# A feature-crossing tower for 1024 rows: the first three pairs of blocks pass two layers by halves of their columns, with TensorE spreading the layer's rows in PSUM

### What is the reference?

```python
x0 = xk = e
for W in (W0, W1, W2):                       # (32, 32, 64), (32, 64, 64), (32, 64, 64)
    xk = relu(einsum('bmd,bhd,mhk->bkd', x0, xk, W))
    outs.append(sum(xk, axis=2))
z = concatenate(outs, axis=1)                # (1024, 192)
h = concatenate([z, dense_ctx], axis=1)      # (1024, 208)
h = maximum(h @ W_top1 + b_top1, 0)          # 512
h = maximum(h @ W_top2 + b_top2, 0)          # 256
return h @ W_top3                            # (1024, 1)
```

### Which lines change?

The first three pairs (0, 1 and 2) pass layers 1 and 2 by halves of the batch rows. A half now lies in 256 columns on both groups of 64 partitions, where it was 512 columns on one group; the order of columns in `x_scratch`, `squares`, `acc`, the dense input and the output follows. A half product takes two tiles of `xrep` at once (still 128x2048 elements), a set of a layer is eight of them, four for each half, and the half's `y[1]` is rectified and replicated while the other half's products are made. TensorE spreads the rows of layer 1 for pairs 0 to 2 into PSUM, for pairs 1 and 2 into the banks of `sums`; no transfer to `yrep1` is issued for them. The three pairs go one after the other (layer 1, layer 2 of the same pair); the order of the later pairs (a layer 1 ahead of the layer 2 before it) starts at pair 4. Pair 1 also passes layer 0 by halves. Further, the ids of pair 0 are loaded and offset apart from the rest, part of the warm-up matmuls is moved behind the first sums, and a pair's store to DRAM is two transfers a chunk, where it was one, from pair 3 on. The diff, cut to its core:

```diff
-AHEAD = 4
 REPLICATED = 16 * 4
-WARM_UP = 28
-ROUNDS = (PAIRS - 4) // SLOTS
+HALVED = 3
+SPREAD = 3
+WARM_UP, WARM_ON = 24, 8
+ROUNDS = (PAIRS - 8) // SLOTS
...
-        spread_half = [banks[:, 2 + 2 * c:4 + 2 * c, :] for c in range(2)]
-        spread_all = banks[:, 2:6, :].rearrange("p (c s) x -> p s c x", c=2)
+        def rows(p, c):
+            at = 2 + 2 * c if p == 0 else 4 + 2 * c
+            return banks[:, at:at + SS, :]
...
-            return 16 * p if isinstance(p, int) and p < 2 else 16 * p - 8
+            return 16 * p if isinstance(p, int) and p <= HALVED else 16 * p - 8
         def first2(p):
-            return 8 if isinstance(p, int) and p < 1 else PAIRS * 16 - 8 if isinstance(p, int) and p == PAIRS - 1 \
-                else 16 * p + 16
-        def filled1(par, half):
-            return half if par == 0 else half + 1
+            return 16 * p + 8 if isinstance(p, int) and (p < HALVED or p == PAIRS - 1) else 16 * p + 16
...
-            pool.wait_ge(ids_in, 16)
-            nc.gpsimd.tensor_tensor(rows_sb[:], ids_sb[:, 0:BATCH // QUADS],
-                                    ids_sb[:, BATCH // QUADS:].to_broadcast([P, BATCH // QUADS]),
-                                    ALU.add).then_inc(rows_ready, 1)
-            pool.wait_ge(rows_ready, 1)
+            def rows_of(some, ready):
+                nc.gpsimd.tensor_tensor(rows_sb[:, some], ids_sb[:, 1 + some.start:1 + some.stop],
+                                        ids_sb[:, 0:1].to_broadcast([P, some.stop - some.start]),
+                                        ALU.add).then_inc(ready, 1)
+            pool.wait_ge(ids_first, 16)
+            rows_of(slice(0, JS), rows_first)
+            pool.wait_ge(rows_first, 1)
...
+                    if p == 0 and j == JS // 2:
+                        pool.wait_ge(ids_in, 16)
+                        rows_of(slice(JS, BATCH // QUADS), rows_ready)
...
+                if halved:
+                    sp.dma_start(x_dram[slot][:, HALF * c:HALF * c + HALF].rearrange("m (q x) -> q m x", q=QUADS),
+                                 emb[slot][:, CCOLS * c:CCOLS * c + CCOLS]).then_inc(x_stored[slot][c], 16)
+                else:
+                    for g in range(2):
+                        sp.dma_start(x_dram[slot].rearrange("m (g c q x) -> c g q m x", g=2, c=2, q=2)[c, g],
+                                     emb[slot][P // 2 * g:P // 2 * g + P // 2, CCOLS * c:CCOLS * c + CCOLS]
+                                     ).then_inc(x_stored[slot][c], 16)
...
-                for t in range(AHEAD):
+                for t in range(TS):
...
+            load_xrep(1, 0, 1)
+            store_x(2, 0, True)
+            for n in range(1, 1 + HALVED):
+                load_during(0, n, True)
...
+            def half_layer0(p, c):
+                act.wait_ge(layer0_done, p)
+                act.wait_ge(gathered[p][c], GATHERED)
+                nc.scalar.activation(own[:, CCOLS * c:CCOLS * c + CCOLS], emb[p][:, CCOLS * c:CCOLS * c + CCOLS],
+                                     ACT.Square).then_inc(own_squared if c else own_half, 1)
                 for q in range(QUADS):
-                    at = HALF * c + CCOLS * q
-                    act.wait_ge(sums_ready, QUADS * c + q + 1)
-                    nc.scalar.activation(squares[:, :, at:at + CCOLS], sums[q].rearrange("p (k x) -> p k x", k=SUMS),
+                    act.wait_ge(sums_ready, SQ * p + QUADS * c + q + 1)
+                    nc.scalar.activation(by_halves(squares[:])[:, :, q // 2, c, q % 2, :],
+                                         sums[q].rearrange("p (k x) -> p k x", k=SUMS),
                                          ACT.Square).then_inc(squared, 1)
-                act.wait_ge(layer0_done if c else layer0_first, 1)
-                nc.scalar.activation(y[0][UNITS * c:UNITS * c + UNITS, :], acc[0][UNITS * c:UNITS * c + UNITS, :],
-                                     ACT.Relu).then_inc(relued[0] if c else relued_first, 1)
+                act.wait_ge(layer0_done if c else layer0_half, p + 1)
+                if p:
+                    act.wait_ge(reduced[0], p)
+                    act.wait_ge(spread_done, p + 1)
+                at = 2 * CCOLS * c
+                nc.scalar.activation(y[0][:, at:at + 2 * CCOLS], acc[0][:, at:at + 2 * CCOLS],
+                                     ACT.Relu).then_inc(relued[0] if c else relued0_half, 1)
...
+                if isinstance(p, int) and p < SPREAD:
+                    return
...
+            def half_relu1(p, c):
+                act.wait_ge(prod_used, first1(p) + TS // 2 * (c + 1))
+                if p:
+                    act.wait_ge(reduced[1], p)
+                    act.wait_ge(yrep2_half[c], REPLICATED * p)
+                at = 2 * CCOLS * c
+                nc.scalar.activation(y[1][:, at:at + 2 * CCOLS], acc[1][:, at:at + 2 * CCOLS],
+                                     ACT.Relu).then_inc(relued[1] if c else relued1_half, 1)
+                act.wait_ge(relued[1] if c else relued1_half, p + 1)
+                if p >= 2:
+                    act.wait_ge(prod_ready, first2(p - 2) + TS)
+                replicate(yrep2[p % 2], y[1][:], yrep2_half[c], c)
...
+                half_layer0(0, c)
+            for c in range(2):
+                half_relu1(0, c)
+            for c in range(2):
+                half_layer0(1, c)
             relu2(0)
-            squares_of(0, 2)
-            relu0(0, 2)
-            relu1(0, 1)
-            squares_of(0, 3)
-            relu0(0, 3)
-            relu1(0, 2)
-            relu2(1)
+            for p in range(1, HALVED):
+                for c in range(2):
+                    half_relu1(p, c)
+                squares_of(0, p + 1)
+                relu0(0, p + 1)
+                relu2(p)
+            squares_of(0, HALVED + 1)
+            relu0(0, HALVED + 1)
+            relu1(0, HALVED)
...
-            def products_ahead(c):
-                dve.wait_ge(spread_done, c + 1)
-                for t in range(AHEAD):
-                    dve.wait_ge(xrep_in[0][t] if c else xrep_first[t], 16)
-                    x_c = xrep[0][:, t:t + 1, HALF * c:HALF * c + HALF].to_broadcast([P, SS, HALF])
-                    made = nc.vector.tensor_tensor(prod[t][:, :, HALF * c:HALF * c + HALF], x_c, spread_half[c],
-                                                   ALU.mult)
-                    if c:
-                        made.then_inc(prod_ready, 1)
-            def products_spread(t):
-                dve.wait_ge(xrep_in[0][t], 16)
-                dve.wait_ge(prod_used, t - RING + 1)
-                nc.vector.tensor_tensor(
-                    prod[t % RING][:].rearrange("p s (c x) -> p s c x", c=2),
-                    xrep[0][:, t:t + 1, :].to_broadcast([P, SS, COLS]).rearrange("p s (c x) -> p s c x", c=2),
-                    spread_all, ALU.mult).then_inc(prod_ready, 1)
+            def half_products(at, u, c, xr, rows_of_half, pitch):
+                if not (isinstance(at, int) and at + u < RING):
+                    dve.wait_ge(prod_used, at + u - RING + 1)
+                x_u = xr[:, 2 * u:2 * u + 2, HALF * c:HALF * c + HALF]
+                tiles = bass.AP(x_u.tensor, x_u.offset, [x_u.ap[0], [COLS, 2], [0, SS], [1, HALF]])
+                rows_u = bass.AP(rows_of_half.tensor, rows_of_half.offset,
+                                 [rows_of_half.ap[0], [0, 2], [pitch, SS], [1, HALF]])
+                nc.vector.tensor_tensor(prod[u][:].rearrange("p s (a x) -> p (s a) x", a=2).rearrange(
+                    "p (t s) x -> p t s x", t=2), tiles, rows_u, ALU.mult).then_inc(prod_ready, 1)
+            def half_layer1(p, c, between):
+                dve.wait_ge(spread_done, p + 2 if p else c + 1)
+                for u in range(TS // 2):
+                    if p == 0 or c == 0:
+                        for t in (2 * u, 2 * u + 1):
+                            dve.wait_ge(xrep_first[t] if p == c == 0 else xrep_in[p % 2][t], 16 * (p // 2 + 1))
+                    half_products(first1(p) + TS // 2 * c, u, c, xrep[p % 2], rows(p, c), HALF)
+                    for m, of in between.get(u, ()):
+                        reduce_d(m, of)
...
+            def half_layer2(p, c, between):
+                dve.wait_ge(yrep2_half[c], REPLICATED * (p + 1))
+                for u in range(TS // 2):
+                    half_products(first2(p) + TS // 2 * c, u, c, xrep[p % 2],
+                                  yrep2[p % 2][:, :, HALF * c:HALF * c + HALF], COLS)
+                    for m, of in between.get(u, ()):
+                        reduce_d(m, of)
...
-            products_ahead(0)
-            reduce_d(0, 0)
-            products_ahead(1)
-            for t in range(AHEAD, TS):
-                products_spread(t)
-            reduce_d(1, 0)
-            layer2(0, 0, {})
-            reduce_d(0, 1)
-            layer1(0, 1, {4: ((2, 0),)})
-            layer1(0, 2, {1: ((0, 2),), 3: ((1, 1),)})
-            layer2(0, 1, {3: ((0, 3),), 6: ((1, 2),)})
```

(172 more changed lines are left out.)

179 lines of the change are left out of this document (92 added, 87 removed).

### What did one profiled run look like?

One profiled execution on the slowest core, in us unless ns is written; L12 is line 12 of the kernel. 1 busy time (PEld: TensorE's weight loads), 2 busy tenths in 40 slices (PEclk: granted clock), 3 DMA queues, 4 the chain that ended last, 5 costly groups with the idle time before them and its releaser, 6 DMA issues.

```text
span 683.2 us, 9198 instructions
## 1 busy us (share of the span) xinstructions
PE 624.9 (91%) x3452; PEld 240.7 (35%) x3452; DVE 597.4 (87%) x319; ACT 117.9 (17%) x249; POOL 446.1 (65%) x261
## 2 busy tenths in 40 slices
PE   5783969499999999998999999999999999999997
PEld 2231323133323433343433433344333433342324
DVE  1272946499999999999899999999999999999993
ACT  0200202020202130201212130202121120210101
POOL 6777888888888888888888888888888000000000
PEclk9787889699999999999999999999999999999999
DMA  5558740519192735647191826556381909273200
GB/s 181 131 162 299 222 107 5 130 34 325 29 303 88 244 141 164 227 104 283 35 321 39 294 90 211 181 144 240 91 298 42 338 5 299 80 266 107 64 12 1
DMA packets 58433, 108.26 MB, mean 158 GB/s; under 512 B 15649, under 2 KB 24721, under 8 KB 58402
## 3 DMA queue, kind: packets, MB, share of 16 engines
q1 hardware_dynamic: 30578, 70.86, 29.0%
q10 hardware_dynamic: 19632, 34.85, 17.7%
q0 software_dynamic: 8192, 2.11, 3.2%
HBM read 72.42 MB, written 2.10 MB: 109 GB/s over the span
## 4 chain that ended last, share of the span: by engine, by line
PE 66%; DVE 16%; issue 9%; DMA 5%; ACT 2%; ACTq 1%; POOL 1%; DVEq 0%
PE banks L605 45%; DVE prod L427 14%; PE banks L547 9%; PE banks L531 5%; DMA yrep<-y 4%; PE banks L551 2%; DVE zt L451 2%; PE banks L624 1%; PE banks L616 1%; ACTq L286 1%; POOL emb L178 1%; ACT squares L310 1%; DMA ids_sb<-in_ids 0%; PE banks L631 0%; DMA emb<-in_table,rows_sb 0%
## 5 line engine op out<-in xcount | busy, mean ns | idle before, releaser
L427 DVE TENSOR_TENSOR prod<-xrep,yrep 128x2048 f32<-128x2048 f32 x247 | 549.2, 2288 | 33.8 <-DMA yrep<-y 29.8
L605 PE MATMUL banks<-prod,w_sb 128*64 128x512 f32 x2048 | 474.1, 604 | 41.1 <-DVE prod L427 38.9
L178 POOL DMA_INDIRECT emb<-in_table,rows_sb x256 | 445.3, 1740 | 78.0 <-issue 77.7
L605 PEld LDWEIGHTS banks<-prod,w_sb 128*64 128x64 f32 x2048 | 143.5, 138 | 325.1 <-issue 269.3
L299 ACT ACTIVATE squares<-banks 128x512 f32<-128x512 f32 x120 | 62.0, 603 | 103.9 <-PE banks L531 103.9
L547 PE MATMUL banks<-squares,w_sb 128*64 128x512 f32 x256 | 73.5, 616 | 4.3 <-ACT squares L310 4.3
L451 DVE TENSOR_REDUCE zt<-y 128x512 f32 (+1 forms) x48 | 32.8, 682 | 18.8 <-ACT y L313 5.2
L531 PE MATMUL banks<-emb,pick_sb 32*128 32x256 f32 (+1 forms) x544 | 38.0, 394 | 3.4 <-DMA emb<-in_table,rows_sb 3.4
L531 PEld LDWEIGHTS banks<-emb,pick_sb 32*128 32x128 f32 x544 | 24.5, 188 | 30.6 <-issue 29.6
L547 PEld LDWEIGHTS banks<-squares,w_sb 128*64 128x64 f32 x256 | 18.8, 140 | 42.1 <-issue 39.8
L325 ACT ACTIVATE y<-banks 128x512 f32<-128x512 f32 x15 | 9.0, 600 | 133.0 <-PE banks L551 116.0
(11 more groups left out here) (42 smaller groups left out, 65.1 us busy)
## 6 DMA issues: line engine op xcount, KB each, us to landing
xrep<-x_scratch SPq DMA_DIRECT2D x124, 512.0 KB, 7.1
yrep<-y ACTq DMA_DIRECT2D x124, 256.0 KB, 7.5
emb<-in_table,rows_sb POOLq DMA_INDIRECT x256, 3.3
x_scratch<-emb SPq DMA_DIRECT2D x32, 64.0 KB
xrep<-x_scratch SPq DMA_DIRECT2D x8, 256.0 KB, 3.9
w_sb<-in_w ACTq DMA_DIRECT2D x2, 512.0 KB, 5.5
feat<-zt SPq DMA_DIRECT2D x46, 16.0 KB
wt_sb<-in_wt ACTq DMA_DIRECT2D x1, 512.0 KB
```

The costliest lines, as they stand in the source:

```text
L178: nc.gpsimd.indirect_dma_start(emb[slot][:, j * DIM:j * DIM + DIM], None, table, bass.IndirectOffsetOnAxis(ap=rows_sb[:, JS * p + j:JS * p ...
L427: nc.vector.tensor_tensor(prod[t % RING][:], xr[:, t:t + 1, :].to_broadcast([P, SS, COLS]), yr[:], ALU.mult).then_inc(prod_ready, 1)
L605: mm = nc.tensor.matmul(to[UNITS * c:UNITS * c + UNITS, :], w[:, t, s, :], prod[t % RING][:, s, HALF * c:HALF * c + HALF], start=(t == 0 a ...
```

### How fast was the old version?

| what | value |
|---|---|
| median of 3 runs (lowest, highest) | 686.62 us (685.72, 689.97) |
| the profiled execution: its own time, its span | 685.03 us, 683.2 us |
| busy share PE, DVE, ACT, POOL | 91%, 87%, 17%, 65% |
| 0 to 27 us: busy PE, DVE; granted clock | 16.81, 1.90 us; 0.87 |
| 27 to 129 us: busy PE, DVE; granted clock | 70.60, 56.43 us; 0.84 |
| 129 to 660 us: busy PE, DVE; granted clock | 518.72, 527.01 us; 0.99 |
| 660 to 683.2 us: busy PE, DVE; granted clock | 18.82, 12.08 us; 1.00 |

### What was predicted before the run?

VectorE bounds the kernel, gapless from 129 us; first product 27, busy 56, dearer products 1, idle 14 sum to 98 us where 128.7 stood, so 686.6 - 31 = 655.6, say 656 us; no range given, the rival ends at 690.

### Did it help?

New time over old: 0.9834, so faster.

The kernel after took 676.16 us (median of 4 runs, 674.07 to 677.41), beside 686.49 for the kernel before: a ratio of 0.9834 with a 95% interval from 0.9800 to 0.9868. Forecast were 656 us, 31 us less than before. The direction was right, and a third of that gain came: 10.3 us. On a second chip the same kernel gave 0.9899 (0.9860 to 0.9937), so the gain lies between 0.6 and 2%. The profiled execution took 676.97 us, its span 675.2 us, against 683.2.

A forecast was written before the change was run, and what follows sets the result against it.

The forecast's parts named there:

- Bound and place: VectorE, nearly without gaps from 129 us, stays so; the change acts on the start, where VectorE idles 44 us.
- Halves hide a replication: A half's rectification and replication lie under the other half's four products, 8.98 us; layer 1 of pairs 1 and 2 needs no replication.
- The rival that I named: In-order TensorE and shared PSUM banks make each of three pairs wait 15 us or more: 690 us; no chance given.
- The idle time left over: VectorE idles 1 to 3 us at each passage between halves and pairs, about 4 us at pair 3; together 14 us.
- the sum: Start-up to VectorE's gapless stretch: 27 + 56 + 1 + 14 = 98 us where 128.7 stood, about 31 us less.
- A replication's duration: Replication of y takes 4.46 to 7.33 us each time; 29.8 us of VectorE's idle time was put down to it.
- The start: Layer 0's weighing of the first half takes about 3 us on both column groups, not 6.09; products start near 27 us.

### Why two thirds of the forecast gain did not come

**The main cause of the outcome.** The change moved waits more than it removed them. VectorE, which is nearly without gaps later on, started its first product 5.2 us sooner (23.25 in place of 28.46), and its gaps from there to the 57th product fell only from 44.6 to 39.85 us. (The 57th is the first from which both kernels run in the same steady order.) Of these 39.85, 19.5 lie in three gaps on the way into pair 1 (5.93, 6.70, 6.86), and 16.3 at the switch from halves to whole pairs (8.99 before layer 1 of pair 3, 3.06 and 4.29 before that of pair 4). The median fell by 10.3 us, where 31 had been forecast.

**Bound and place: right.** I took VectorE as what bounds both kernels behind the start, and the gain as coming from the start alone. VectorE was busy for about 441 of the 445 us from 200 to 645 us in both kernels, and a product cost 2.28 us from PSUM and from SBUF.

**Halves hide a replication: right for pairs 1 and 2.** I expected one half's rectification and replication to lie under the products of the other half. From 79.4 to 158.3 us, pairs 1 and 2 left VectorE idle for 4.0 us in all. The rival that I named, three pairs of 15 us of waiting each, is not in the trace; but pair 0 alone lost 19.5 us on its way into pair 1.

**The idle time left over was put at 14 us: the step that failed.** I let VectorE's 44 us of idle time shrink to 14 us, 1 to 3 at each passage between halves and pairs and 4 at pair 3. It was 39.85 us: the three passages into pair 1 took 5.93, 6.70 and 6.86 us, and the switch to whole pairs 16.3 in place of 4. Of the 26 us missing, 3.75 came back as the first product began at 23.25 us and not at 27.

**And the sum was struck at the wrong place.** I subtracted 31 us because the product that stood at 128.7 us would stand at 98. The 25th product did begin at 98.17 us, but that match is luck: 19.5 us of idle time lay before it, where my 14 us were to last until behind pair 3, and the earlier start made up for most of the difference. And at that point the kernel before had already entered its pipelined order, and had paid for it with 14.74 us of waiting in front of 128.74. The new kernel enters that order at pair 3, so that this toll still lay ahead of it. The lead was 30.6 us at the 25th product, 17.9 at the 49th and 10.4 at the 57th. The second pair of the switch, pair 4, was not in my sum: its layer 1 follows directly on that of pair 3, so it has only that one set to hide behind. The replication of pair 4 took 4.51 us; it was late since TensorE's program had pair 4's layer 0 between contractions of late products. With that layer 0 moved ahead of them, and nothing else changed, the waits of 3.06 and 4.29 us went and the kernel took 666.4 us (0.971 of before).

**A replication's duration: taken too low.** I took 4.46 to 7.33 us from the trace of before (a third one there, in front of the 25th product, took 4.07). Two of those that mattered took 11.13 and 9.89 us, beside loads of `xrep`, while the DMA engines moved about 400 GB/s in all for most of the time. With pair 4's loads held back until pair 3's rows had landed, the replication took 5.09 us and the wait in front of pair 3 fell from 8.99 to 4.82 us. With pair 1's loads held, the one of 11.13 us took at most 2.8 and the wait of 6.70 us went, but 2.54 us of waiting came back one replication later. The Trainium skill, page "DMA: Bandwidth & Descriptors", section "Queues, rings and completion order", says that each DMA engine takes turns between its queues packet by packet. By that rule a small transfer shares the engines with a full queue of loads though it is on another queue, and the trace agrees: 128 KB in each of four transfers took 11.13 us beside the loads, while 256 KB in each of four took 4.51 us without them.

**TensorE's order made a second wait out of the first.** Pair 1's sums stood behind the contraction of the products that the late replication held up. With only these sums, their layer 0 and the spread moved ahead of it, the gap of 6.86 us disappeared while that for the replication stayed (6.74 us); the kernel took 671.7 us, 0.978 of before.

**Are these the missing 20 us?** Mostly. With TensorE's order changed at pairs 1 and 4 and pair 4's loads held, the kernel took 659.8 us, 0.963 of before, while the kernel after, unchanged, took 677.7 us (0.990) on the same chip; forecast had been 656. With pair 1's loads held as well it was no better, 661.9 us (0.963): TensorE then did pair 1's layer 0 while products waited for it, and VectorE stood for 6.53 us for a free place in the ring. So about 6.5 us at pair 1 is one chain, and neither of these ways of moving its parts took it away; what would is open. At the 57th product, pair 1's loads held brought 4.0 us, its order changed 6.0, pair 4's loads held 2.8 and its order changed 8.1; all four together brought 14.4, and not the 20.9 of their sum.

**The start.** I forecast the first product at 27 us, from layer 0's weighing on both column groups alone (about 3 us in place of 6.09), and it came at 23.25. The weighing took 1.95 us at a granted clock of 1.00. With ids and warm-up as before, it took 3.68 us at 0.50 and the first product came at 28.02, only 0.4 us sooner than in the kernel before; so the earlier ids and the warm-up, which my sum left out, made most of the lead. The clock did part of it: from 15 to 23 us it was 1.00, and with only the warm-up matmuls back in their old place 0.62. With the warm-up alone undone the first product came at 25.84 us and the span was 678.4 us against 674.6, but the medians, 679.8 and 677.7 us, are not apart by more than their intervals; and two runs that left the start as it is had their first product at 24.35 and 25.38 us, at clocks of 0.85 and 0.82. How much of the gain the start is was not settled.

**The end.** Of the lead of 9.7 us at the last products, 8.0 us were left in the span. VectorE's wait for the last rectified rows of before and, in the second fence, of after:

```profile
675.80 0.69 DVE L451 TENSOR_REDUCE zt<-y 128x32 f32<-128x512 f32 x1 [5.11 <-ACT y L349]
```

```profile
667.77 0.69 DVE L533 TENSOR_REDUCE zt<-y 128x32 f32<-128x512 f32 x1 [6.76 <-ACT y L412]
```

The last contractions of the kernel after, in this execution, fell in a stretch of granted clock 0.67 (660 to 665 us), those of before in one of 1.00. The same wait was 6.80 us in the second profile of the kernel after, and 5.11 us with only the warm-up undone or only pair 4's layer 0 moved, edits that leave the end as it is, but 6.80 with only pair 4's loads held; whether the change plays a part in it was not tested.

### What carries over to other kernels?

When a change reorders a start-up, compare the two kernels at the first point at which both are in the same steady order, not at the first gapless moment of the old one: a toll that the old kernel has paid by then may still lie ahead of the new one. In an in-order program, put the work that depends on nothing late ahead of the work that may be late, but only while its engine really idles there; and when transfers on the critical chain share the DMA engines with bulk loads that are not urgent, hold the bulk until the small ones have landed, and look which transfer it meets next.

### What did the hardware show that I had not expected?

GpSimd's gathers ran at half their speed while VectorE read both operands from SBUF, and at full speed while it read one from PSUM. Busy times of before, in two stretches in which VectorE has no gap (start:end, length, PE, PEld, DVE, ACT, POOL busy us with instructions, granted clock, DMA share, GB/s):

```profile
40.00:50.00 10.00, 9.12 (x36) 3.59 (x38) 9.99 (x7) 0.00 (x0) 7.57 (x8) 0.83 0.21 42
...
140.00:150.00 10.00, 10.00 (x60) 3.62 (x58) 10.00 (x6) 2.07 (x4) 8.78 (x5) 1.00 0.05 3
```

In the first, products come from PSUM, and the eight gathers took 0.94 to 0.95 us each; so did those from 53 to 59 us, where VectorE mostly stood still. In the second both operands are in SBUF, and those that start in it took 1.90 us each. In the kernel after, with more products from PSUM, the 256 gathers were busy for 426.4 us in place of 445.3. No wait from 50 us on is put down to a gather in either trace, so it cost nothing there. That the operand's place is the cause was not tested by an edit.

After TensorE stood still for 4.22 us, the next 16 matmuls of 128x256 took 3.68 us, and in a gapless stretch 16 of them took 1.95. The Trainium skill, page "TensorE: Matmul & The Clock Gate", Part 1, has the clock fall to 1.2 GHz when the engine is idle and rise to 2.4 GHz under work; the granted clock of 0.50 from 65 to 70 us agrees. These 16 matmuls stand in the chain that set VectorE's next wait. In the run with only pair 4's layer 0 moved, the clock from 65 to 70 us was 0.67, they took 3.32 us, and that wait was 5.99 us in place of 6.86. So a wait of VectorE that starves TensorE can be paid a second time.
